# A graph network on one core: GpSimd gathers every tile of rows, SyncE and ScalarE load none row by row

## The edit

The two tiles `OWN` of a full iteration become gathers of GpSimd like the other 54, so it gathers all 1661 tiles of a table. The row loads, their lists, their semaphores and the preparation of the lists go. ScalarE keeps the copies of indices and the square roots, SyncE the loads and stores of the tails.

```diff
-OWN = (UN - 2, UN - 1)
-BY_SYNC, BY_ACT = range(2)
-LIST = 16
-LISTS = P // LIST
-AT_ONCE = (3, 3, 1)
...
@@ Prologue.sync
-        sync.dma_start(self.own_i[:, :, :], self.edges[self.SRC][0:IT * UN * P].rearrange("(i u e) -> i u e", u=UN, e=P)[:, OWN[0]:UN, :]
-                       ).then_inc(self.own_moved, 16)
...
-        sync.wait_ge(self.dve_cast, 3)
-        sync.dma_start(self.c.own_d[0:IT], self.own_i[:, :, :]).then_inc(self.own_moved, 16)
-        sync.dma_start(self.c.own_d[IT:IT + 1], self.own_i[0:1, :, :]).then_inc(self.own_moved, 16)
-        sync.wait_ge(self.own_moved, 48)
...
@@ Prologue.dve
-        dve.wait_ge(self.own_moved, 16)
-        dve.tensor_scalar(self.own_i[:, :, :], self.own_i[:, :, :], float(ROW), None, ALU.mult).then_inc(self.dve_cast, 1)
...
@@ Gathers.run
-                        if s < skip or (part is FULL and s in (OWN[:BY_ACT] if first else OWN)):
+                        if s < skip:
                             continue
                         pool.indirect_dma_start(
...
-    def load_own(self, nc, eng, o, lists):
-
-        c = self.c
-        to, table = c.rows[:, self.place(OWN[o]), :].bitcast(U8), self.table.bitcast(U8).rearrange("n b -> (n b)")
-        for first in [n * LIST for n in lists]:
-            _, starts = nc.values_load_multi_w_load_instructions(
-                c.list_i[o][0:1, first:first + LIST], engines=bass.OrderedEngineSet([eng.engine]),
-                min_val=0, max_val=(N - 1) * ROW, skip_runtime_bounds_check_because="nodes of the graph")
-            for row, start in enumerate(starts, first):
-                eng.dma_start(to[row:row + 1, :], table[bass.ds(start, ROW)].unsqueeze(0)
-                              ).then_inc(self.own[o][row // (P // OWN_SEMS)], 16)
...
@@ Gathers.wait_rows
-        if part is FULL and h == RING - 1:
-            gathered = KG - len(OWN)
-            if k == 0:
-                pe.wait_ge(self.landed[h], i * (gathered * 16) + (gathered + 1) * 16)
-            by = k - gathered
...
-        elif k == 0:
+        if k == 0:
             pe.wait_ge(self.landed[h], (i * KG + half) * 16)
...
@@ relational_sum and plain_sum, the program of ScalarE
                 if part is FULL:
-                    indices_and_own(nc, act, g, q, i)
+                    for p in range(PR):
+                        g.take(act, p, q, i + 1)
             by_chunk(act, c, q, iteration, tail.act_early, tail.act_late)
-            g.list_there(act, BY_ACT, q, IT)
             g.again(act, q)
...
@@ rows_and_chunks, now chunks_by, the program of SyncE
-        def reach(k):
-            def rows_of(i, part):
-                g.fetch_list(sync, BY_SYNC, i)
-                g.own_free(sync, BY_SYNC, q, i)
-                g.load_own(nc, sync, BY_SYNC, range(LISTS))
-            passes_to(sync, c, k, rows_of)
...
-        reach(0)
         tail.load_late(sync, Chunk(q, 0, q * NCH))
...
```

More of the change, by code:

```diff
@@ L76 @@
 assert DEG_COLS % DEG_PARTS == 0 and DEG_ROWS <= P
-OWN = (UN - 2, UN - 1)
-BY_SYNC, BY_ACT = range(2)
-LIST = 16
-LISTS = P // LIST
-AT_ONCE = (3, 3, 1)
-OWN_SEMS = 2
-ROW = 4 * D
 IOTA_BANK = 3
@@ L127, in build @@
         dinv_d = scratch("dinv_d", NPAD)
-        own_d = nc.dram_tensor("own_d", (IT + 1, len(OWN), P), I32, kind="Internal").ap()
         c = Shared()
@@ L153, in build @@
         c.gs8 = sb("gs8", [1, NG])
-        c.list_i = [sb(f"list_i{o}", [1, P], I32) for o in range(len(OWN))]
         c.step_t, c.step_g, c.carry = sb("step_t", [P, 1]), sb("step_g", [P, 1]), sb("carry", [P, 1])
@@ L161, in build @@
         c.ends_i = sb("ends_i", [1, 1 + NCH], I32)
-        c.top, c.own_d = top, own_d
+        c.top = top
         c.passed = top.enter_context(nc.semaphore("passed"))
@@ L360, in __init__ @@
         assert 6 * w <= ACC and UN * P <= E
-        self.own_i = sb("own_i", [IT, len(OWN), P], I32)
         self.early_i, self.early_f = sb("early_i", [UN, P], I32), sb("early_f", [UN, P])
@@ L370, in __init__ @@
          self.act_cast, self.tiles, self.turned, self.node_src_out, self.lo_hi_rel_out, self.steps, self.zeroed,
-         self.ready, self.iota_in, self.own_moved) = (
+         self.ready, self.iota_in) = (
             sem(n) for n in ("padded", "consts", "ident", "weights_in", "early_in", "early_turned", "dve_cast",
                              "act_cast", "tiles", "turned", "node_src_out", "lo_hi_rel_out", "steps", "zeroed",
-                             "ready", "iota_in", "own_moved"))
+                             "ready", "iota_in"))
         self.raw_in = [sem(f"raw_in{n}") for n in range(3)]
@@ L501, in act @@
         zero(act, c, c.acc[:, :]).then_inc(self.zeroed, 1)
-        act.wait_ge(self.own_moved, 48)
         act.wait_ge(self.ready, 1)
@@ L733, in __init__ @@
         assert [s.num - self.landed[0].num for s in self.landed] == list(range(RING + PAIR))
-        self.own = [[sem(f"own{o}_{b}") for b in range(OWN_SEMS)] for o in range(len(OWN))]
-        assert [s.num - self.landed[-1].num for own in self.own for s in own] == list(range(1, len(OWN) * OWN_SEMS + 1))
-        self.list_in = [sem(f"list_in{o}") for o in range(len(OWN))]
         self.cleared = sem("cleared")
@@ L795, in run, with iteration @@
     def run(self, pool, ready, stored):
-        def iteration(q, i, part, skip=0, first=False):
+        def iteration(q, i, part, skip=0):
             for p in part.pairs:
@@ L813, in one_round @@
         def one_round(q, skip=0):
-            iteration(q, 0, FULL, skip, first=True)
+            iteration(q, 0, FULL, skip)
             with pool.Fori(1, IT) as i:
@@ L820, in run @@
         pool.sem_inc(self.cleared, 1)
-        for own in self.own[BY_ACT]:
-            pool.sem_inc(own, 1)
         one_round(0, EARLY[self.turns])
@@ L834, in run @@
                 pool.dma_reset(landed)
-                pool.sem_clear(range(self.landed[0].num, self.own[-1][-1].num + 1))
+                pool.sem_clear(landed)
                 pool.sem_inc(self.cleared, 1)
-                for own in self.own[BY_ACT]:
-                    pool.sem_inc(own, 1)
                 one_round(q)
@@ L842, in run @@
             self.early(pool, rounds, stored)
[L844 to L856, removed]
-    def load_own(self, nc, eng, o, lists):
-        c = self.c
-        to, table = c.rows[:, self.place(OWN[o]), :].bitcast(U8), self.table.bitcast(U8).rearrange("n b -> (n b)")
-        for first in [n * LIST for n in lists]:
-            _, starts = nc.values_load_multi_w_load_instructions(
-                c.list_i[o][0:1, first:first + LIST], engines=bass.OrderedEngineSet([eng.engine]),
-                min_val=0, max_val=(N - 1) * ROW, skip_runtime_bounds_check_because="nodes of the graph")
-            for row, start in enumerate(starts, first):
-                eng.dma_start(to[row:row + 1, :], table[bass.ds(start, ROW)].unsqueeze(0)
-                              ).then_inc(self.own[o][row // (P // OWN_SEMS)], 16)
     def wait_rows(self, pe, part, h, i, k):
         tiles, half = part.of(h), halves(part, h)
-        assert OWN == (UN - 2, UN - 1)
-        if part is FULL and h == RING - 1:
-            gathered = KG - len(OWN)
-            if k == 0:
-                pe.wait_ge(self.landed[h], i * (gathered * 16) + (gathered + 1) * 16)
-            by = k - gathered
[L879 to L885, removed]
-        elif k == 0:
+        if k == 0:
             pe.wait_ge(self.landed[h], (i * KG + half) * 16)
@@ L930, in sync @@
         tail.start_sync(sync)
-        rows_and_chunks(nc, sync, c, g, tail, rounds_of(sync, c, 0, most))
+        chunks_by(sync, c, g, tail, rounds_of(sync, c, 0, most))
         sync.sem_inc(c.over, 1)
@@ L1125, in relational_sum @@
     return Programs(sync, scalar, gpsimd, tensor, vector)
[L1128 to L1147, removed]
 def plain_sum(nc, ctx, c, g, tail, early):
@@ L1172, in sync @@
         tail.start_sync(sync)
-        rows_and_chunks(nc, sync, c, g, tail, rounds_of(sync, c, 1, most))
+        chunks_by(sync, c, g, tail, rounds_of(sync, c, 1, most))
     def scalar(act):
@@ L1293, in rows_in, with chunks_by @@
     return (ch.i + 1) * (16 * tables)
-def rows_and_chunks(nc, sync, c, g, tail, rounds):
+def chunks_by(sync, c, g, tail, rounds):
     with sync.Fori(0, rounds) as q:
-        def reach(k):
-            def rows_of(i, part):
-                g.fetch_list(sync, BY_SYNC, i)
-                g.own_free(sync, BY_SYNC, q, i)
-                g.load_own(nc, sync, BY_SYNC, range(LISTS))
-            passes_to(sync, c, k, rows_of)
         def finish(ch):
@@ L1319, in rows_and_chunks @@
             m = sync.snap(q * NCH + k)
-            reach(k)
             tail.load_late(sync, Chunk(q, k, m))
@@ L1325, in rows_and_chunks @@
         tail.load_early(sync, two[1])
-        reach(NCH - 2)
-        reach(NCH - 1)
         for ch in two:
```

## What the kernel has to compute

```python
def _rgcn_layer(x, W, SW, b, src, dst, rel):
    xt = jnp.einsum('nd,rde->rne', x, W)
    msg = xt[rel, src]
    agg = jax.ops.segment_sum(msg, dst, num_segments=x.shape[0])
    return jax.nn.relu(agg + x @ SW + b)
...
    deg = jax.ops.segment_sum(jnp.ones_like(dst, dtype=jnp.float32), dst, num_segments=N)
    d_invsqrt = (jnp.maximum(deg, 1.0) ** (-0.5))[:, None]
    feat = jax.nn.relu(x @ W1 + b1)
    h = feat * d_invsqrt
    agg = jax.ops.segment_sum(h[src], dst, num_segments=N)
    feat = feat - agg * d_invsqrt
    return feat @ W2 + b2
...
    x = _layernorm(x + L0(x))      # two relational layers
    x = _layernorm(x + L1(x))      # the graph layer
```

## Where the time went without the edit

| what | us |
|---|---|
| median of 3 runs | 6080.87 |
| lowest and highest | 6078.07, 6091.26 |
| the profiled execution, time | 6060.48 |
| its span | 6058.8 |
| GpSimd busy | 4554.2 (75%) |
| TensorE matmuls busy | 3415.6 (56%) |
| VectorE busy | 1978.6 (33%) |
| ScalarE busy | 130.0 (2%) |

### Profiler output for the unedited kernel

How to read it: one execution, slowest core, us unless ns; L and a number is a source line. 1 busy time by engine, 2 the same in 40 slices (tenths; PEclk the granted TensorE clock), 3 DMA queues, 4 the chain that set the end, 5 groups by cost and what they waited for, 6 DMA issues and landing times.

```text
span 6058.8 us, 99977 instructions
## 1 busy us (share of the span) xinstructions
PE 3415.6 (56%) x13625; PEld 2381.7 (39%) x13626; DVE 1978.6 (33%) x3147; ACT 130.0 (2%) x430; POOL 4554.2 (75%) x4822
## 2 busy tenths in 40 slices
PE   4566666666666666666656666664434444344444
PEld 3333434443344433334433334344433333333333
DVE  6454444544455323233332333341111111111111
ACT  1000000000000000000000000000000000000000
POOL 7777777777777777777777777767777777777776
PEclk7776777767677777777777676775555555555555
DMA  3222222222222222222222222222222222222222
GB/s 78 65 59 63 66 59 63 59 66 62 59 63 65 60 65 68 68 68 61 73 63 68 68 61 75 69 60 60 61 58 62 61 61 61 58 65 58 61 62 60
DMA packets 239445, 385.74 MB, mean 64 GB/s; under 512 B 106473, under 2 KB 137532, under 8 KB 239100
## 3 DMA queue, kind: packets, MB, share of 16 engines
q0 software_dynamic: 153984, 315.67, 20.8%
q1 hardware_dynamic: 61768, 60.65, 3.2%
q10 hardware_dynamic: 23348, 6.44, 0.5%
HBM read 356.60 MB, written 25.75 MB: 63 GB/s over the span
## 4 chain that ended last, share of the span: by engine, by line
POOL 56%; issue 22%; PE 10%; ACTq 6%; DVE 3%; DMA 1%; SPq 1%; DVEq 0%; POOLq 0%; ACT 0%
POOL rows L808 56%; PE bank L980 5%; ACTq L867 5%; PE bank L1008 2%; ACTq L863 2%; DVE acc L1090 1%; SPq L867 1%; POOL rows L790 1%; PE bank L1565 0%; PE bank L1354 0%; PE bank L1573 0%; DMA rows<-x_d,idx 0%; PE bank L1347 0%; DVE r_agg L1104 0%; DMA rows<-x_d 0%
## 5 line engine op out<-in xcount | busy, mean ns | idle before, releaser
L808 POOL DMA_INDIRECT rows<-in_x_dram,idx x1604 | 1519.1, 947 | 492.8 <-issue 486.4
L808 POOL DMA_INDIRECT rows<-x_d,idx x1590 | 1505.2, 947 | 485.5 <-issue 483.9
L808 POOL DMA_INDIRECT rows<-h_d,idx x1583 | 1495.6, 945 | 483.7 <-issue 483.7
L1008 PE MATMUL bank<-r_S,rows 128*128 128x128 f32 x6644 | 1163.7, 343 | 835.5 <-DMA rows<-x_d,idx 296.1
L1008 PEld LDWEIGHTS bank<-r_S,rows 128*128 128x128 f32 x6644 | 1084.1, 251 | 945.1 <-issue 933.4
L1211 PE MATMUL bank<-r_S,rows 128*128 128x64 f32 x3322 | 767.6, 424 | 1084.9 <-DMA rows<-h_d,idx 1064.8
L1211 PEld LDWEIGHTS bank<-r_S,rows 128*128 128x128 f32 x3322 | 726.2, 330 | 1128.8 <-DMA rows<-h_d,idx 618.0
L1104 DVE COPY r_agg<-bank 128x512 f32<-128x512 f32 x476 | 324.1, 688 | 1369.7 <-PE bank L1008 1343.6
L1255 DVE TENSOR_TENSOR acc<-acc,bank 128x64 f32 x238 | 52.9, 222 | 1561.5 <-PE bank L1211 1545.7
L1046 DVE TENSOR_TENSOR r_S<-bank,key 128x1792 f32<-128x1792 f32 x238 | 479.2, 2014 | 0.6 <-issue 0.6
L980 PE MATMUL bank<-r_agg,w2s 128*128 128x512 f32 (+1 forms) x512 | 448.5, 1045 | 32.0 <-DVE r_agg L1104 32.0
(11 more groups left out here) (157 smaller groups left out, 1304.8 us busy)
## 6 DMA issues: line engine op xcount, KB each, us to landing
rows<-in_x_dram SPq DMA_DIRECT2D x3712, 0.5 KB
rows<-x_d SPq DMA_DIRECT2D x3712, 0.5 KB
rows<-h_d SPq DMA_DIRECT2D x3712, 0.5 KB
rows<-in_x_dram ACTq DMA_DIRECT2D x3584, 0.5 KB
rows<-x_d ACTq DMA_DIRECT2D x3584, 0.5 KB
rows<-h_d ACTq DMA_DIRECT2D x3584, 0.5 KB
rows<-in_x_dram,idx POOLq DMA_INDIRECT x1604, 2.7
rows<-x_d,idx POOLq DMA_INDIRECT x1590, 2.8
```

Of the source, the lines that this page charges most:

```text
L808: pool.indirect_dma_start(out=self.c.rows[:, self.place(s), :], out_offset=None, in_=self.table[:, :], in_offset=bass.IndirectOffsetOnAxis ...
L1008: mm = pe.matmul(agg_ps[j][:, bass.ds(offs[j * KG + k], TK)], c.rows[:, g.place(h * KG + k), :], S[:, pb, j * KG + k, :], start=False, sto ...
```

## Timing with the edit

New time over old: 1.0301, so slower.

The changed kernel takes 6256.15 us (median of 8 runs, 6254.81 to 6256.74), the kernel before beside it 6072.52 us (8 runs, 6059.88 to 6091.26): a ratio of 1.0301, with a 95% interval of 1.0288 to 1.0315. That is 183.6 us more. The profiled execution took 6254.77 us, over a span of 6252.2.

What follows compares the result with a forecast made beforehand. The prediction took GpSimd's rate of issuing gathers as the bound: 171 x 1.249 = 214 us, taken as 212 for a shorter change of tables, added to the kernel before, gave 6293 us, with a range of 6272 to 6312.

Steps and rivals of the forecast that it cites:

- That GpSimd's issue bounds the kernel: Whole kernel: GpSimd's gather issue rate sets the time; 4812 gathers at 1.249 us make 6010 of 6059 us.
- 171 gathers at 1.249 us each, 213.6 us: GpSimd's queue: 57 more gathers for each table, 171 in all, each adding one full step, 214 us together.
- A freer SyncE may shorten the change of tables by a few microseconds, so I take 212: Change from one table to the next: SyncE without row loads may save a few microseconds, so 214 becomes 212 us.
- That nothing comes back in the pace of the gathers: Gather steps: 1.24 us both with row loads and among the second table's early gathers without, so removing loads returns nothing.
- The base: Time of the kernel before, 6080.87 us, median of three runs, to which the forecast added its sum.
- The range: Whole kernel: predicted time between 6272 and 6312 us, around 6293.
- The other side: GpSimd's issue gap: step falls from 1.249 to 1.20 us, kernel ends at about 6050 us; chance of faster by over 0.2%: 0.02.

## Looking back

### Why the prediction was right in direction and gross price, and 37 us too high

The change made the kernel 3.0% slower, 183.6 us (6072.52 to 6256.15), because GpSimd's issue of gathers paces all of it and 171 gathers more stand on it. Each takes about 0.945 us busy and 0.305 us until the next can start, 1.25 us in all. The prediction was 6293 us: 171 x 1.249 = 213.6, less about 2 for a shorter change of tables, on a base of 6080.87.

- **That GpSimd's issue bounds the kernel: right.** In the trace of the changed kernel GpSimd and its issue time are 96% of the chain that ended last. With the two tiles left out altogether the kernel took 6053.83 us; with them put back as gathers of 64 rows instead of 128, on the same chip, 6257.26: 203.4 us for 168 gathers, 1.211 us each. So the price is the instruction, and halving what it carries saves 0.04 us of 1.25. The Trainium skill says in "DMA: Bandwidth & Descriptors", section "Anatomy of one DMA — SWDGE (gpsimd) path", that one can emit many descriptors before the added cost shows; these two steps, 1.21 us with 64 rows and 1.25 with 128, agree.
- **171 gathers at 1.249 us each, 213.6 us: right as a gross price.** The three loops grew by 207.2 us for 171 gathers, busy and idle together. The 6.4 us missing are shorter waits for index copies (5.1 to 1.5 us) and a mean busy time 0.6 ns shorter, 2.7 us over the 4,777 gathers of the loops before, which is less than two runs of one kernel differ by.
- **"A freer SyncE may shorten the change of tables by a few microseconds, so I take 212": the step that failed, mis-sized at about 2 us where it measured 13.8.** Between the second table's last gather and the third's first early one GpSimd waited 18.1 us before and 4.5 us after, and the early gathers took 13.8 us less in all. The prediction had named this place as part of the span but had not read the wait there, nor what the row loads kept late at the end of a table: TensorE waited 14.7 us for ScalarE's last single rows in the last full iteration, and it had already fallen some 9 us behind the gathers by the iteration before (99.4 us ahead of the table's last gather, where a kernel with one of the two tiles row-loaded is 108.3 or 108.8). So it multiplied by the weights late, and the tail and its stores, for which GpSimd waits, were late too. Freeing SyncE does shorten that wait, as the prediction had it: with SyncE's tile alone handed to GpSimd it was 7.2 us. With ScalarE's alone handed over it was 4.8. (Either also lengthens GpSimd's iteration by a gather; these runs do not separate that from the freed queue.) Either tile's row loads by themselves cost 6.5 us or less; together they cost about 24 (the kernel without the two tiles took 6053.83 us with three gathers more, the kernel before 6074.46 beside it), 12 to 14 of them in this wait. Why the two add up to more than their sum was not taken further.
- **That nothing comes back in the pace of the gathers: right, but not by the rows it was read from.** The step of 1.24 us "in a full iteration, where the row loads run" lies between 1905.47 and 1906.71 us, while SyncE's row loads ended at 1889.4 and began again at 1906.63, and ScalarE's ended at 1896.8 and began again at 1906.85. So but for its last 0.08 us this step, too, saw no row load issued, and the two steps that the prediction compared could not tell. Over the whole trace an ordinary step (1.20 to 1.28 us between two starts) averages 1.2488 us while row loads are issued and 1.2483 clear of them.
- **The base, to which the sum was added: too high, and of a kernel whose runs differ.** The median of three runs, 6080.87 us, was 8.4 us above the median of eight. And the traced run of the kernel before, 6060.48 us, was one of its fastest, while that of the changed kernel, 6254.77, was 1.4 below its median; so the medians lie 9.8 us closer than the two traced spans, which differ by 193.4. A second trace of the kernel before, of a 6070.59 us run, has the same gathers with 10.9 us more busy time in all. That the runs around the median are slower for the same reason is likely, but only this one such run was traced, and why the step differs between runs is open.
- **The sum of the miss.** The 213.6 comes down by 13.8 (change of tables), 6.4 (the loops) and 9.8 (medians against traced spans) to 183.6. These 30 us, less the 2 already allowed, and the 8.4 of the base make the 37, 6256 where 6293 was predicted. With the change of tables sized right the forecast would have been 6281, inside its range of 6272 to 6312; the loops and the base took it out.
- **The range** of 40 us left no room for its base: three runs of before already spread over 13 us, and all eight over 31.
- **The other side** (the step falls to 1.20 us without the row loads) did not come. In profiled runs of 6060.48 us before and 6254.77 us after, the gathers' mean is 945 to 947 ns in both.

### What to carry to other kernels

Where one engine issues back to back for the whole span, a tile moved onto it costs that engine's full step, and a tile kept on other queues is worth that step, less what its rows come late: here 171 steps of 1.25 us against about 24 us, even at 128 small DMAs a tile. The Trainium skill's "Perfetto Trace Analysis", section "DMA Optimizations", says that spreading DMAs over the engines that can issue them may help when descriptor generation is the limit; here the kernel that spreads them takes 183.6 us less, while no run here shows how much of a gather's 0.945 us is descriptor generation. Before the gross price is forecast as the net one, look at each place where the bounding engine does wait, however short the list, and ask whether the work that goes away was what it waited for; and take the base time from many runs, since the profile may be of one of the fastest.

### What the runs showed of the hardware

- A gather of 64 rows of 512 bytes kept GpSimd busy for 0.90 to 0.91 us where one of 128 rows took 0.94 to 0.95; the gap after either was 0.30 to 0.31 us.
- The same gathers took a mean of 945 to 947 ns in one run of the kernel before and 948 to 950 ns in another, with no longer waits; over some 4,800 gathers that is 10.9 us. The changed kernel ran at 6255 and at 6265 us on one chip. What sets the level is not shown.
- About 7,300 single-row DMAs for each table on the queues of SyncE and ScalarE left the gathers' pace nearly as it was: 947, 947 and 945 ns with them, 947, 945 and 945 without. Within the first trace of the kernel before, an ordinary step averages 1.2488 us while such DMAs are issued and 1.2483 clear of them.
